# A transformer block with self-attention, cross-attention and a gated feed-forward part: four small reorderings on ScalarE and VectorE

### What is the reference?

```python
# B, S, D = 2, 1024, 256; T, DC = 64, 192; 16 heads of 64; D_FF = 1024; all float32
def attention(xq, xkv, wq, wk, wv, wo, bo):
    q, k, v = (heads of xq @ wq), (heads of xkv @ wk), (heads of xkv @ wv)
    attn = softmax(einsum('bihd,bjhd->bhij', q, k) * 64 ** -0.5)
    return einsum('bhij,bjhd->bihd', attn, v).reshape(B, S, 1024) @ wo + bo

h = layernorm(x, ln1_g, ln1_b)
x = attention(h, h, sa_wq, sa_wk, sa_wv, sa_wo, sa_bo) + x
h = layernorm(x, ln2_g, ln2_b)
x = attention(h, cond_emb, ca_wq, ca_wk, ca_wv, ca_wo, ca_bo) + x
h = layernorm(x, ln3_g, ln3_b)
p = h @ ff_w1 + ff_b1
out = (p[..., :1024] * gelu(p[..., 1024:])) @ ff_w2 + ff_b2 + x
```

### Which lines change?

In cross-attention VectorE makes the low part of the fourth bank at the head of a step, before the tile's maximum, where it was behind the subtraction of the transposed probabilities. With it the order of FILL changes (the third "vw" piece at 4, the first layer norm halves at 5 and 6), the first layer norm's root and centring move one tile later, and `invert_sd` moves ahead of the tile's sum. In self-attention the two roots move from t = 0 of a head to t = 3 of the head before; the statistics of the second batch element are taken one head earlier, and the reciprocals follow at t = 6. The gates and gated products of F = 0 and 1 are issued in the steps C = 16 and 17, where they came behind the whole of cross-attention.

```diff
-        FILL = {2: ("vw", 0), 3: ("vw", 1), 4: ("ln", 2, 0), 5: ("ln", 2, 1), 6: ("vw", 2), 7: ("vw", 3),
+        FILL = {2: ("vw", 0), 3: ("vw", 1), 4: ("vw", 2), 5: ("ln", 2, 0), 6: ("ln", 2, 1), 7: ("vw", 3),
                 8: ("ln", 3, 0), 9: ("ln", 3, 1), 13: ("ln", 4, 0), 14: ("ln", 4, 1)}
 # TensorE, fill(C)
-                    elif i == 2:
+                    elif i == 3:
                         pe.wait_ge(d_ll, 6)
...
                     if (i, k) == (2, 0):
-                        pe.wait_ge(d_vw, 6)
+                        pe.wait_ge(d_vw, 7)
 # ScalarE
+            def gate(F):
+                act.wait_ge(s_ff, F + 1)
+                if F >= 2:
+                    act.wait_ge(d_u, F - 1)
+                nc.scalar.activation(G[F % 2], SC[F % 2][:, 0:BANK], ACT.Gelu,
+                                     bias=b1[:, NF + F % NF:NF + F % NF + 1]).then_inc(a_g, 1)
...
-                    if (h, t) == (NH - 4, 0):
+                    if (h, t) == (NH - 5, 3):
                         act.wait_ge(d_mv, 2 * NT)
                         root(slice(NT, 2 * NT), a_sd)
-                    if (h, t) == (HS - 3, 0):
+                    if (h, t) == (HS - 4, 3):
                         act.wait_ge(d_lm, NT)
                         root(slice(0, NT), a_lr)
...
-                if C in (3, 11):
-                    j = 1 if C == 3 else 2
+                if C in (4, 11):
+                    j = 1 if C == 4 else 2
                     act.wait_ge(d_lm, NT * (j + 1))
                     root(slice(NT * (j % 2), NT * (j % 2) + NT), a_lr)
-                if C in (4, 12):
-                    centre(2 if C == 4 else 4)
+                if C in (5, 12):
+                    centre(2 if C == 5 else 4)
...
+                if C >= NC:
+                    gate(C - NC)
+            for F in range(1, 2 * B * NF + 1):
+                if 2 <= F < 2 * B * NF:
+                    gate(F)
 # VectorE, self-attention
-                    if h == NH - 6:
+                    if h == NH - 7:
...
                         stats(NT + t, X[:, 1, t, :], d_st)
-                    if h == NH - 5 and t < 4:
+                    if h == NH - 6 and t < 4:
...
-                    if (h, t) == (NH - 5, 7):
+                    if (h, t) == (NH - 5, 6):
                         dve.wait_ge(a_sd, 3)
...
-                    if (h, t) == (HS - 3, 1):
+                    if (h, t) == (HS - 4, 6):
                         invert_sd(0)
+                    if (h, t) == (HS - 3, 2):
 # VectorE, cross-attention
             for C in range(2, NC + 3):
+                if C - 1 in FILL:
+                    kind, i = FILL[C - 1][:2]
+                    if kind == "vw":
+                        split_vw(1, i, MISC)
+                    else:
+                        split_z(i, FILL[C - 1][2], MISC)
                 if C < NC:
                     ca_sub(C)
+                if C in (4, 11):
+                    invert_sd(1 if C == 4 else 2)
                 if C < NC + 1:
                     ca_sum(C - 1)
...
-                if C - 1 in FILL:
-                    kind, i = FILL[C - 1][:2]
-                    if kind == "vw":
-                        split_vw(1, i, MISC)
-                    else:
-                        split_z(i, FILL[C - 1][2], MISC)
...
-                if C in (3, 11):
-                    invert_sd(1 if C == 3 else 2)
+                if C in (NC, NC + 1):
+                    gated(C - NC)
```

More of the change, by code:

```diff
@@ L1005, in _ @@
             act.wait_ge(m_gb[0], 32)
+            act.wait_ge(m_cst, 64)
             for c in range(4):
@@ L1093, in _ @@
                     centre(3 if C == 6 else 5)
[L1095 to L1106, removed]
-                    else:
-                        act.wait_ge(s_co, NC - (F <= 2))
-                    nc.scalar.copy(PT[0][:, (F - 1) % NPT, :], U32[(F - 1) % 2]).then_inc(a_uh, 1)
+                if C >= NC:
[3 more added lines that the diff above has]
+                    gate(F)
+                act.wait_ge(d_u, F)
+                if F - 1 >= NPT:
+                    act.wait_ge(s_w2, F - NPT)
+                else:
+                    act.wait_ge(s_co, NC - (F <= 2))
+                nc.scalar.copy(PT[0][:, (F - 1) % NPT, :], U32[(F - 1) % 2]).then_inc(a_uh, 1)
                 if F == 7:
@@ L1229, in ca_sum, with gated @@
                 V.reciprocal(crec[:, C % 2, :], csum[:, C % 2, :]).then_inc(d_cr, 1)
+            def gated(F):
+                dve.wait_ge(a_g, F + 1)
+                if F >= 2:
+                    dve.wait_ge(d_ul, F - 1)
+                V.scalar_tensor_tensor(U32[F % 2], SC[F % 2][:, BANK:2 * BANK], b1[:, F % NF:F % NF + 1], G[F % 2],
+                                       ALU.add, ALU.mult).then_inc(d_u, 1)
             dve.wait_ge(s_pre, 1)
@@ L1346, in _ @@
                     ln_stats(2, range(4 * r, 4 * r + 4))
[L1348 to L1360, removed]
+            for F in range(1, 2 * B * NF + 1):
+                if 2 <= F < 2 * B * NF:
+                    gated(F)
+                dve.wait_ge(a_uh, F)
+                V.tensor_tensor(PT[1][:, (F - 1) % NPT, :], U32[(F - 1) % 2],
+                                PT[0][:, (F - 1) % NPT, :].bitcast(F32), sub).then_inc(d_ul, 1)
                 if F in LN_FF:
```

### Where does the old version spend its time?

The page is one execution under the profiler, slowest core; times in us unless marked ns, Lnnn a source line. Parts: engine busy times, 40 slices in busy tenths (PEclk is TensorE's granted clock), DMA queues, the critical chain, the costliest instruction groups (busy, mean ns, idle before and its releaser), DMA issues.

```text
span 1110.0 us, 28602 instructions
## 1 busy us (share of the span) xinstructions
PE 1042.7 (94%) x12270; PEld 844.9 (76%) x12270; DVE 832.8 (75%) x977; ACT 624.0 (56%) x1120; POOL 307.8 (28%) x280
## 2 busy tenths in 40 slices
PE   8899999999989999999999999988997788899998
PEld 6677777777767787777777777766786677888887
DVE  4698888788988878888888888998675668455333
ACT  3666656666567666665666656667553334334322
POOL 5122322332322133432223322222331256701000
PEclk9999999999999999999999999999998999999999
DMA  6896676478554758656575775783110001000000
GB/s 151 239 223 158 139 137 147 102 158 173 123 125 101 161 127 167 149 124 146 116 166 119 148 154 120 145 214 82 40 39 1 1 19 48 30 1 19 19 1 39
DMA packets 178367, 121.39 MB, mean 109 GB/s; under 512 B 142656, under 2 KB 158528, under 8 KB 173760
## 3 DMA queue, kind: packets, MB, share of 16 engines
q1 hardware_dynamic: 177280, 116.40, 48.5%
q0 software_dynamic: 960, 3.15, 0.9%
HBM read 56.60 MB, written 12.58 MB: 62 GB/s over the span
## 4 chain that ended last, share of the span: by engine, by line
PE 78%; DVE 11%; ACT 5%; issue 4%; POOL 1%; DVEq 0%; ACTq 0%; POOLq 0%
PE W L628 20%; PE SC L603 17%; PE W L640 9%; PE SC L692 8%; PE W L578 7%; PE W L702 4%; PE W L588 4%; PE SC L680 4%; ACT OTF L954 3%; DVE nmax L1170 2%; DVE PR L1175 2%; PE W L868 1%; DVE cmax L1215 1%; DVE PR L1219 1%; DVE PT_lo L1324 1%
## 5 line engine op out<-in xcount | busy, mean ns | idle before, releaser
L946 ACT ACTIVATE PR<-SC,nmax 128x1024 f32<-128x1024 f32 x256 | 285.9, 1117 | 231.6 <-DVE nmax L1170 231.2
L1170 DVE TENSOR_REDUCE nmax<-SC 128x1 f32<-128x1024 f32 x256 | 308.0, 1203 | 98.8 <-PE SC L603 98.7
L1175 DVE STREAM_TRANSPOSE PR<-PR 128x1024 f32<-128x1024 f32 x256 | 315.1, 1231 | 1.4 <-ACT PR L946 1.2
L603 PE MATMUL SC<-QKS 128*128 128x512 f32 x1024 | 297.5, 417 | 15.7 <-ACT PR L946 12.4
L464 POOL TENSOR_TENSOR X<-f_raw,X 128x512 f32<-128x512 f32 x128 | 164.9, 1289 | 504.6 <-ACT f_raw L965 504.6
L628 PE MATMUL W<-PR,V 32*64 32x256 f32 x8192 | 240.9, 379 | 1.7 <-issue 1.7
L603 PEld LDWEIGHTS SC<-QKS 128*128 128x128 f32 x1024 | 184.3, 188 | 76.2 <-issue 25.9
L628 PEld LDWEIGHTS W<-PR,V 32*64 32x64 f32 x8192 | 185.4, 132 | 51.0 <-issue 24.2
L640 PE MATMUL W<-wo,OTF 128*128 128x256 f32 x512 | 134.4, 385 | 8.3 <-ACT OTF L954 7.3
L640 PEld LDWEIGHTS W<-wo,OTF 128*128 128x128 f32 x512 | 93.9, 189 | 37.4 <-ACT OTF L954 21.3
L965 ACT ACTIVATE f_raw<-W,rden 128x256 f32<-128x256 f32 x256 | 106.7, 473 | 0.1
(11 more groups left out here) (127 smaller groups left out, 1456.0 us busy)
## 6 DMA issues: line engine op xcount, KB each, us to landing
QKS<-QKT SPq DMA_DIRECT2D x64, 512.0 KB, 6.3
V<-scratch_v SPq DMA_DIRECT2D x128, 256.0 KB, 4.9
QKS<-QKT SPq DMA_DIRECT2D x128, 128.0 KB, 4.9
scratch_v<-VST SPq DMA_DIRECT2D x32, 256.0 KB, 4.9
wo<-in_L_xattn_sa_wo_dram SPq DMA_DIRECT2D x64, 64.0 KB, 3.0
f_raw<-in_L_xattn_ff_w_dram POOLq DMA_DIRECT2D x12, 256.0 KB, 3.5
X<-in_x_dram SPq DMA_DIRECT2D x4, 512.0 KB, 5.0
w_raw<-in_L_xattn_sa_wk_dram SPq DMA_DIRECT2D x16, 128.0 KB, 3.5
```

Of the source, the lines that this page charges most:

```text
L603: last = mm(SC[t % 2][:, cols], QKS[:, 3 * s, t * P:(t + 1) * P], QKS[:, 3 * s + 1 + l, cols], start=(l == 0), stop=(l == 1))
L946: nc.scalar.activation(PR[:, NT * s + t, :], SC[t % 2][:, :], ACT.Exp, bias=nmax[:, t % 4:t % 4 + 1], accum_out=den[:, s, t:t + 1]).then_i ...
L1170: V.tensor_reduce(nmax[:, t % 4:t % 4 + 1], SC[t % 2][:, :], AX, ALU.max, negate=True).then_inc(d_max, 1)
L1175: V.transpose(tile, tile).then_inc(d_tr, 1)
```

### What were the times without the change?

| | us |
|---|---|
| time, median of 3 runs (lowest, highest) | 1113.36 (1111.23, 1114.26) |
| the profiled execution: its own time / its span | 1111.83 / 1110.0 |
| TensorE matmul busy | 1042.7 (94%) |
| VectorE, ScalarE, GpSimd busy | 832.8, 624.0, 307.8 |
| TensorE waits at the third up-projection, L692 for VectorE's first gated product (L1355) | 1.2 |
| the first two score matmuls of a cross-attention tile (L680): at 820.25, behind no wait / at 839.38, behind a wait | 0.71 / 1.42 |
| ScalarE's table load, each | 1.28 |
| VectorE's low part of a bank (L1163, L1202) | 0.68 |

### What did the forecast say?

TensorE was taken to bound the kernel at both places. Gains of 23.3, 6 and 1.2 us (together 30.5), plus 5 for slow matmuls, less 7 for new waits, net about 28: 1085 us, 1077 to 1095 in 8 of 10.

### Did it help?

The edit saved 2.6% of the run time.

The changed kernel took 1082.61 us (median of 4 runs, 1080.77 to 1087.92) beside 1112.30 us for the kernel before on the same chip: 0.9742 of it, 95% interval 0.9699 to 0.9786, so 29.7 us less. The profiled execution took 1080.77 us, its span 1079.0.

The account below looks back on a forecast made before the run.

Parts of the forecast that it names:

- The mechanism forecast for cross-attention: Cross-attention: VectorE makes the low part while otherwise idle waiting for scores, so the bank is free before TensorE returns.
- The waits for the low part: Cross-attention, fourth bank: TensorE's waits for VectorE's low part, 23.3 us in all, nearly all expected to go.
- Slow matmuls behind the waits: Matmuls behind such waits run slower, 1.42 us against 0.71 for two; estimated 5 us more to win.
- New waits: Waits that grow or appear as a faster TensorE meets GpSimd's weight splits and a busy VectorE; 7 us taken off.
- The two roots in self-attention: Self-attention: table loads run during TensorE's first burst at t = 3, removing idle times of 3.15 and 2.93 us; counted 6 us.
- The earlier gates of the feed-forward part: Third up-projection: earlier gates free the scores' bank for it, saving 1.2 us.
- strongest way to a slower time: Cross-attention's 23.3 us return as GpSimd waits, roots' waits shift, low parts add 7 us: 1120 us; slower had chance 0.03.

### Why was the prediction right in direction and size, and which of its terms were not?

The main cause of the measured 29.7 us is the place of VectorE's low part of the fourth PSUM bank in cross-attention. With that part alone moved, the kernel before took 1083.22 us in place of 1111.08, and the stretch from the first cross-attention scores to the third up-projection 138.0 us in place of 168.8; the whole change takes 137.9 there. With the low part alone put back, the changed kernel took 1109.44 us, 0.9982 of before (0.9955 to 1.0009).

The forecast was 1085 us, 1077 to 1095; measured were 1082.61. The mechanism forecast for cross-attention is the one that the runs show. That the net of 28 us came so near to 29.7 is in part luck: several terms were off, and the errors cancel.

- The waits for the low part. The prediction read 23.3 us of TensorE's idle time in front of pieces of work in the fourth bank and said that nearly all would go. All of them went: TensorE now finds the bank free. This step was right, as was its reason, that ScalarE's high part lay ready long before VectorE came to it (in one piece at 853.0 and 860.8 us, 7.8 us apart) and that VectorE was idle at the head of a step (45.3 us in all in front of the 16 maxima of the kernel before, waiting for scores; 15.2 us are left). Not in every step: in two of them it is now busy without a gap.
- Slow matmuls behind the waits, estimated at 5 us; one pair of score matmuls behind a wait took 1.42 us in place of 0.71. The term was mis-sized: the same 840 matmuls took 139.3 us before and 129.5 after, 9.8 us less, at a granted clock of 0.93 and then 0.99. The two durations belong to the two levels of the clock: the granted clock was 0.50 (1.2 GHz) around the slow pair, from 839 to 843 us, and 1.00 (2.4 GHz) around the fast one, from 820 to 826. TensorE fell to the lower level behind the 4.7 us wait that ended at 837.9 and behind some of the 2.3 us waits (0.50 from 871 to 874 us, but 1.00 from 861.5 to 865), and stayed there for several matmuls each time. The Trainium skill says in "TensorE: Matmul & The Clock Gate", section "What's actually happening", that the throttled clock is the default and that activity releases it; the trace agrees, with 0.93 where TensorE idled 29.5 of 168.8 us and 0.99 where it idled 8.4 of 137.9.
- New waits, for which 7 us were taken off. This was the second mis-sized term, the other way: TensorE's waits for the normalisation on GpSimd grew from 4.4 to 7.8 us, 3.4 us. The faster TensorE meets both engines that the prediction named, VectorE and GpSimd, and for less: VectorE, late behind its statistics and the low part, gave two new waits of 1.57 and 0.77 us, which show as waits for GpSimd's normalisation; GpSimd's own weight splits gave one of 0.71 us and lengthened one from 2.96 to 3.25 us.
- The two roots in self-attention, counted at 6 us, because their table loads would run while TensorE is in the first of a head's two bursts of probabilities times values. They run for the most part behind it: at the first root TensorE's first burst ended at 306.4 us, the root with its two loads took ScalarE from 305.88 to 308.68, and TensorE made scores until 308.4 and then went into the second burst, until 312.1, which hides the late exponential. The two waits of 3.15 and 2.93 us went, but in the head behind the first a wait of 0.34 us grew to 1.75, behind VectorE's centring. With the roots alone moved TensorE's waits for an exponential fell by 5.2 us, from 12.4 to 7.2. In time the roots alone gave 1108.81 against 1111.08 us, ratio 0.9959 (0.9930 to 0.9988): 1.3 to 7.8 us less. The waits show the mechanism; its size in time is known only so far.
- The earlier gates of the feed-forward part, 1.2 us. TensorE's wait for the first gated product is gone: with everything but the low part changed, TensorE idled 28.3 us in cross-attention against 29.5 before, 1.2 less. But with the low part moved as well the stretch takes the same with that wait (138.0 us, low part alone moved) and without it (137.9), as the waits for GpSimd are 0.8 us longer without it (7.8 against 7.0 us). In the time of the whole change the 1.2 us cannot be told.
- The term that the sum left out. With the earlier gates, ScalarE's wait for the transfers of the constants moved from the feed-forward loop to ScalarE's first instructions. There ScalarE waited 9.95 us for the feed-forward bias, a vector that it first uses about 900 us later; the first layer norm's first gain started at 20.5 us, where it started at 13.6 before, and the first self-attention scores at 43.5 in place of 39.0. With that one wait later, the changed kernel took 1076.69 us and its first scores came at 38.9. The prediction put nothing for this: it spoke of the gates and not of the wait that moved with them.

The traces put it together, cut at the first self-attention scores, the first cross-attention scores and the third up-projection: start +4.5, self-attention -4.8, cross-attention -30.9 (idle -21.1, matmul time -9.8), the rest +0.2; -31.0 us between two profiled executions, -29.7 between the medians.

The prediction's strongest way to a slower time was that the low part in front of the maximum would lengthen the chain and that all the waits would come back at GpSimd. It did not come about: of 23.3 us, 3.4 came back. In the two steps in which VectorE was late the low part did stand in the chain, with 0.66 us each time.

### What carries over to other kernels?

Where one bank is handed round several engines, ask at which time each hand-over's input is ready and at which the engine's program comes to it; that difference (7.8 us in one piece here, for an instruction of 0.68 us) shows where order alone can win. The win itself is what TensorE idled, 2.3 to 4.7 us a piece here. Where TensorE sets the pace, a wait costs more than its length if the granted clock falls behind it: here 9.8 us of matmul time went with 21.1 us of idle time, so count the matmul time of the stretch too. And follow every wait that a reordering moves, not the instructions alone: here one wait, placed early for a use 900 us later, held ScalarE for 9.95 us and the start of the kernel for 4.6.

### What was not expected of the hardware?

Executions of one kernel differ by up to 1% here: 19 executions of the kernel before took 1108.14 to 1119.81 us, their granted clocks 0.979 to 0.989. In the traces lower clocks appear in stretches of self-attention: the profiled execution with the roots alone moved has 0.93 in two stretches of 48 us where that of the kernel before has 1.00. A gain of 2 to 5 us there needs the median of many executions, and one trace can show the opposite.

The table loads cost what their rows show and no more. In the changed kernel the first load, the root, the second load and the first exponential start at 305.88, 307.18, 307.40 and 308.81 us: 2.93 us in all for two loads of 1.28 and a root of 0.21. The first load starts 0.02 us behind the end of the instruction before it. The Trainium skill's "ScalarE: Activation LUTs", section "What ACT_TABLE_LOAD costs", states about 1283 ns for a load, which these rows show, and a drain of about 1380 ns with each switch, which two switches within 2.93 us leave no room for; the measurement decides.
